# A mixture-of-experts kernel with the routing of its last two tiles reordered and its table of further groups built in three parts

### What is the reference?

```python
x = x + xattn(layernorm(x), ctx, ctx, mask, gamma, beta)    # 16 x 64 queries, 1601 keys, 512 wide
x = x + attn(layernorm(x), W_qkv, W_out)                    # 64 x 64 scores within a sequence
xf = layernorm(x).reshape(1024, 512)
top_v, top_i = top_k(xf @ router_w.T, 2)
routing_w = softmax(top_v)
for e in range(8):
    w_e = sum(where(top_i == e, routing_w, 0), axis=-1)
    out += gelu(xf @ w1[e].T) @ w2[e].T * w_e[:, None]      # 512 -> 2048 -> 512
x = x + out
```

### What does the change do?

The diff does five things. GpSimd no longer waits, between the sends of tile 6 and tile 7, for the writes of tile 6 to land, and does not announce them. VectorE writes tile 6's gates and positions ahead of tile 7's choice of experts, and TensorE ranks tile 6 ahead of tile 7's router. One weight block's low part is made by VectorE between `tops` and `copy_pt` of tile 7, and ScalarE makes the high parts of the two blocks ahead of tile 7's copies. The portions of identity turns are 22, 12 and 18 in place of 6, 16 and 12. The table of further groups is built in three parts, after chunks 5, 9 and 13 of the first window.

```diff
+COUNT_AT = (5, 9, 13)
...
-                    ("u", LAST), ("pt", LAST), ("xr", LAST - 1), ("out", LAST), ("logit", LAST - 1),
-                    ("xr", LAST), ("logit", LAST), ("rank", LAST - 1), ("rank", LAST)):
+                    ("xr", LAST), ("rank", LAST - 1), ("logit", LAST), ("rank", LAST)):
...
             def places_kept(t):
                 pool.wait_ge(sent, t * (16 * TOP_K))
-                if t < TILES:
+                if t < LAST:
                     pool.tensor_tensor(small[:, 40 + t:41 + t], small[:, 21:22], small[:, 21:22], ALU.add
                                        ).then_inc(places_free, 1)
             def send(t):
                 par = t % 2
-                if t >= 1:
+                if 1 <= t < LAST:
                     places_kept(t)
...
             turn_own_probs(LAST - 1)
-            keep_busy(6)
             turn_first(LAST)
...
             router(LAST - 1)
-            keep_busy(16)
+            keep_busy(22)
             turn_second(LAST)
+            keep_busy(12)
+            ranks(LAST - 1)
             router(LAST)
-            ranks(LAST - 1)
-            keep_busy(12)
+            keep_busy(18)
             ranks(LAST)
...
             act.wait_ge(pv_block, NBLK * TILES)
+            for j in range(2, 4):
+                split_high(STATIC[0], j)
             copy_fill("g", LAST, gT, shown=by_chunk)
             own_exps(LAST)
             copy_fill("u", LAST, uu)
             copy_fill("xr", LAST - 1, xrT, shown=by_chunk)
-            for j in range(2, 4):
-                split_high(STATIC[0], j)
             copy_fill("xr", LAST, xrT, shown=by_chunk)
...
             tops(LAST)
+            split_low(STATIC[0], 2)
             copy_pt(LAST)
             second_norm(LAST)
             route_first(LAST - 1)
-            route_first(LAST)
             gates(LAST - 1)
             route_second(LAST - 1)
+            route_first(LAST)
             gates(LAST)
             route_second(LAST)
...
-            def count_more():
+            def count_lots():
...
+            def count_steps():
...
+            def count_places():
...
-            for j in range(2, 4):
-                split_low(STATIC[0], j)
+            split_low(STATIC[0], 3)
...
                     low_h(w, c)
+                    if w.kind == 0 and c in COUNT_AT:
+                        (count_lots, count_steps, count_places)[COUNT_AT.index(c)]()
...
-                if w.kind == 0:
-                    count_more()
```

More of the change, by code:

```diff
@@ L1456, in _ @@
             own.then_next(dve.memset(key[:, 0:1], HUGE))
-            by_pair = [P, EXPERTS, EXPERTS]
+            by_pair, wide = [P, EXPERTS, EXPERTS], [P, MORE, EXPERTS]
             own.then_next(dve.tensor_tensor(pairs, key.unsqueeze(1).to_broadcast(by_pair),
@@ L1486, in count_more @@
                     own.then_next(dve.tensor_tensor(step[:, 0:EXPERTS - 1], of[:, 1:], of[:, 0:EXPERTS - 1], ALU.subtract))
-                wide = [P, MORE, EXPERTS]
                 own.then_next(dve.tensor_tensor(past, slot_no[:, 0:MORE, :],
```

### What does the profiler show before the change?

How to read it: one execution, slowest core, us unless ns; L and a number is a source line. 1 busy time by engine, 2 the same in 40 slices (tenths; PEclk the granted TensorE clock), 3 DMA queues, 4 the chain that set the end, 5 groups by cost and what they waited for, 6 DMA issues and landing times.

```text
span 793.1 us, 12354 instructions
## 1 busy us (share of the span) xinstructions
PE 749.5 (95%) x4808; PEld 563.3 (71%) x4808; DVE 433.1 (55%) x988; ACT 305.0 (38%) x508; POOL 152.3 (19%) x160
## 2 busy tenths in 40 slices
PE   5999999999999999986999899999999999999993
PEld 3443345454545453666999899999999998888882
DVE  4123367676767636863556554555556655566521
ACT  2031112132121212240555355556565665666620
POOL 2133030413313110105201111111310211120201
PEclk9999999999999999987999999999999999999997
DMA  9999999999999999411354454555755756574401
GB/s 339 402 421 388 420 383 387 406 380 420 388 420 385 420 418 405 164 40 35 98 199 149 131 163 183 176 177 186 190 187 173 223 192 214 208 238 167 125 1 27
DMA packets 35133, 198.85 MB, mean 251 GB/s; under 512 B 4540, under 2 KB 4924, under 8 KB 14080
## 3 DMA queue, kind: packets, MB, share of 16 engines
q1 hardware_dynamic: 29680, 187.81, 62.0%
q0 software_dynamic: 4672, 9.11, 6.2%
q10 hardware_dynamic: 720, 1.10, 0.5%
HBM read 188.16 MB, written 9.85 MB: 250 GB/s over the span
## 4 chain that ended last, share of the span: by engine, by line
PE 78%; DMA 7%; DVE 5%; issue 3%; SPq 2%; ACT 1%; POOL 1%; POOLq 0%; DVEq 0%; ACTq 0%
PE ps L758 8%; PE ps L799 8%; PE ps L999 8%; PE ps L1001 8%; PE ps L1000 8%; PE ps L1021 4%; PE ps L1023 4%; PE ps L1022 4%; PE ps L1029 4%; PE ps L1028 4%; PE ps L1030 4%; DMA arena<-in_w_out 3%; PE ps L831 3%; DMA arena<-in_ctx_turned 3%; PE ps L814 3%
## 5 line engine op out<-in xcount | busy, mean ns | idle before, releaser
L460 POOL TENSOR_TENSOR small<-small 128x1 f32<-128x1 f32 x64 | 23.2, 362 | 601.0 <-DVE yb_space L1537 197.3
L1001 PE MATMUL ps<-xT,low_a 128*128 128x288 f32 (+5 forms) x384 | 110.1, 287 | 0.0
L1185 ACT ACTIVATE hid<-ps 128x288 f32<-128x288 f32 (+5 forms) x128 | 50.7, 396 | 148.2 <-PE ps L1001 145.7
L1506 DVE TENSOR_TENSOR h_ring<-hid,h_ring 128x288 fp32r<-128x288 f32 (+5 forms) x128 | 55.6, 435 | 94.7 <-ACT h_ring L1190 91.7
L799 PE MATMUL ps<-arena 128*64 128x512 f32 (+1 forms) x416 | 94.5, 598 | 2.3 <-DMA arena<-in_ctx 1.6
L1391 DVE TENSOR_TENSOR low_a<-w_raw_a,high_b 128x2048 fp32r<-128x2048 f32 x32 | 73.2, 2291 | 36.9 <-ACT high_b L1125 35.5
L1078 ACT COPY arena<-ps 128x512 f32<-128x512 f32 (+2 forms) x93 | 43.8, 528 | 111.5 <-PE ps L733 56.2
L758 PE MATMUL ps<-arena 128*64 128x512 f32 x384 | 85.5, 596 | 0.8 <-DMA arena<-in_ctx_turned 0.6
L999 PE MATMUL ps<-xT,high_b 128*128 128x288 f32 (+5 forms) x256 | 74.9, 292 | 0.0
L1000 PE MATMUL ps<-xT,high_b 128*128 128x288 f32 (+5 forms) x256 | 73.4, 287 | 0.0
L1001 PEld LDWEIGHTS ps<-xT,low_a 128*128 128x128 f32 x384 | 72.4, 189 | 0.0
(11 more groups left out here) (196 smaller groups left out, 1628.5 us busy)
## 6 DMA issues: line engine op xcount, KB each, us to landing
arena<-in_ctx_turned SPq DMA_DIRECT2D x48, 1024.0 KB, 23.2
arena<-in_ctx SPq DMA_DIRECT2D x48, 1024.0 KB, 23.4
w_raw_a<-in_w SPq DMA_DIRECT2D x48, 1024.0 KB, 4.8
w_raw_b<-in_w SPq DMA_DIRECT2D x16, 1024.0 KB
arena<-in_mask SPq DMA_DIRECT2D x8, 800.5 KB, 26.7
arena<-in_w_qkv SPq DMA_DIRECT2D x3, 1024.0 KB, 9.8
arena<-in_ctx SPq DMA_DIRECT2D x16, 130.0 KB
out<-res SPq DMA_DIRECT2D x8, 256.0 KB, 22.0
```

What stands on the lines that cost most here:

```text
L1001: mm = pe.matmul(o, w_low[2 * f][:, cols], high[:, k, 0:w.width], start=False, stop=(k == KC - 1))
L1185: nc.scalar.activation(hid[:, c % 2, 0:w.width], bank(c % UP_BANKS)[:, 0:w.width], ACT.Gelu).then_inc(gelu_done, 1)
L1506: dve.tensor_tensor(h_ring[:, c % RING, 1, 0:w.width], hid[:, c % 2, 0:w.width], h_ring[:, c % RING, 0, 0:w.width].bitcast(F32), ALU.subtr ...
```

### What were the times without the change?

| what | value |
|---|---|
| time before, median of 3 | 795.22 us (795.01 to 797.36) |
| profiled execution: its own time, its span | 794.73 us, 793.1 us |
| mean granted TensorE clock | 0.981 of full |
| TensorE, VectorE, ScalarE, GpSimd busy | 749.5, 433.1, 305.0, 152.3 us |
| last position of tile 7 written by VectorE | 356.9 us after the start of the span |
| first matmul of the experts | 378.5 us after the start of the span |

### What was predicted before the run?

The routing, send, fetch and first-turn chain was taken to bound the kernel before the experts, TensorE within them. Savings of 5.5 + 0.3 + 4.7 = 10.5 us gave 784.7 us, between 782.0 and 788.0.

### Faster or slower?

New time over old: 0.9855, so faster.

The changed kernel takes 784.01 us (median of 4, 781.81 to 786.92) against 796.29 us of the kernel before, timed beside it (median of 4, 795.01 to 798.18). The ratio is 0.9855, with a 95% interval of 0.9831 to 0.9879: by the ratio 11.5 us faster, with 9.6 to 13.5 us as bounds (the medians differ by 12.3 us). The profiled execution took 783.22 us with a span of 781.5 us, 11.6 us less than the span before.

A forecast was written before the change was run, and what follows sets the result against it.

The forecast's parts named there:

- 5.5 us to the fetch: Routing, tile 7's last position to first window's fetch: 10.6 us falls to 5.1 us, saving about 5.5 us.
- 0.3 us in the first turns: First turns, between the fetch and the experts: a better TensorE clock may give 0.3 us.
- 4.7 us in the experts: Experts, second window's first chunks: table in three parts wins back 3.25 us of TensorE standstill and 1.5 us of slow clock.
- The strongest way to a slower kernel: First window: parts delay VectorE's chunks, TensorE stalls at each, identity turns hold back tile 7's rank: 798 us; slower 0.02.
- The halved clock behind a stall: Experts, behind the table's stall: TensorE at 0.50 of its clock for about 3 us, losing 1.5 us.
- 0.8 us of friction: Routing, tile 7's positions to the fetch: friction lifts the rebuilt 4.3 us to 5.1 us.
- up to 0.7 us of delay: Routing: tile 7's positions at 356.9 us, or up to 0.7 us later if tile 6's rank or tile 7's router is awaited.
- the early split: Routing, VectorE: the early split fits into a wait of VectorE and costs nothing.

### Why was the prediction right?

**The outcome and its causes.** The kernel became 11.5 us faster (ratio 0.9855, 0.9831 to 0.9879); 784.7 us between 782.0 and 788.0 had been forecast, and 784.01 us was measured. There are two causes. The experts start 7.2 us earlier, because GpSimd stands ready when the last tile's positions are written: from there to its fetch of the first window's list it takes 4.47 us in place of 10.6 us. And one stall of TensorE of 3.25 us with a slower clock behind it is gone, which is 4.4 us by the trace. The two are independent: with the table of further groups back in one piece the fetch did not move, and with the old order and the wait of GpSimd both put back the experts' part took 409.9 us, against 410.3 us in the changed kernel.

The forecast added up 5.5 us to the fetch, 0.3 us in the first turns and 4.7 us in the experts, 10.5 us in all. The traces show 6.25, 0.7 and 4.4 us, and 0.3 us that had come in ahead of the routing by chance. That the time itself came within 0.7 us of the forecast is partly luck: single executions of the changed kernel took 781.81 to 786.92 us.

**The table of further groups: forecast 4.7 us, right.** The forecast took 3.25 us of standstill and 1.5 us of halved clock from the rows behind the table. With the table alone put back in one piece, the kernel took 788.69 us in place of 784.01 us, and TensorE's wait of 3.25 us was back. The three parts, 3.2, 2.1 and 2.0 us long, delayed VectorE's chunk work in the first window little: the work right behind the three parts came 1.3, 0.3 and 0.0 us later than at the same place of the kernel before. TensorE uses that work two chunks later and never waited for it. The strongest way to a slower kernel, stalls at each part, did not occur: the only wait left in the experts' part is 0.3 us, and it had been there before. The halved clock behind a stall is the least sure term: it lasted about 3 us in two traces and about 6 us in a third, behind the same wait of 3.25 us. The Trainium skill says in "TensorE: Matmul & The Clock Gate", Part 1, that the clock has two levels, 1.2 and 2.4 GHz, and that the moment of its change varies from run to run. The traces agree (0.50 and 1.00, 3 and 6 us).

**The routing: forecast 5.5 us to the fetch, measured 6.25 us without the drift ahead of it.** Traces are compared here from the start of tile 7's last normalizing operation on VectorE, since what lies ahead of it drifts by up to 2.6 us between executions. The forecast read 10.6 us from tile 7's last position to the fetch, and rebuilt it as preparation, two issues and the landing, 4.3 us, plus 0.8 us of friction. It measured 4.47 us: the friction was not there. The rest of the difference is the position itself, which came at 9.2 us after tile 7's last normalizing operation in place of 9.3 us, where up to 0.7 us of delay had been allowed. The mechanism held; the allowance was too large.

**The clock in the first turns of the tokens' rows: forecast 0.3 us, measured 0.7 us, not shown to come from the change.** From the fetch to the first expert matmul it was 11.0 us before and 10.3 us after. The kernel with only the table put back in one piece, which does the same up to there as the changed one, took 11.0 us, and the others 10.0 to 11.2 us. So this term moves by more than its size between executions.

**What the forecast did not see: the parts of the routing overlap.** It said that the early split (one weight block's low part made by VectorE ahead of tile 7's routing and not behind it) costs nothing, and did not ask what it gives. Counted from tile 7's last normalizing operation, the fetch began at 19.9 us in the kernel before. With the early split alone in place (and the table's parts and 22 and 12 identity turns) it began at 17.5 us; with GpSimd's wait alone taken away at 15.8 us; with both at 15.8 us again; with the early split and the new order but the wait kept at 13.6 us; with all three at 13.6 us. So in the new order taking the wait away is worth nothing, since tile 6's writes land while VectorE still works on tile 7, while in the old order it is worth 4.1 us by itself and 1.7 us beside the early split. And the early split is worth 2.4 us with the wait and nothing without it. That these 2.4 us are the split's and not the identity turns' is read from the rows below, and was not tried by itself; nor was what the order does with the wait and without the early split.

**Why the split matters: GpSimd is shut out.** The rows of the kernel before, GpSimd and VectorE, show two small operations of GpSimd on 128x1 numbers, which took 0.19 us elsewhere, beside two splits merged in one row:

```profile
359.10 4.48 DVE L1391 TENSOR_TENSOR low_a<-w_raw_a,high_b 128x2048 fp32r<-128x2048 f32 x2
360.10 1.34 POOL L612 TENSOR_TENSOR small<-small 128x1 f32<-128x1 f32 x1 [1.91 <-DMA slots_m<-route]
361.39 2.25 POOL L460 TENSOR_TENSOR small<-small 128x1 f32<-128x1 f32 x1
```

A split takes 2.29 us, so the first of the two ended at 361.39 us and the second at 363.58 us. GpSimd's operations ended at 361.44 and 363.64 us, 0.05 and 0.06 us behind a split. With one split left beside GpSimd and the wait kept, the one operation took 1.69 us and ended 0.04 us behind the split, and the next took 0.19 us. The Trainium skill says in "SBUF — State Buffer", section "SBUF: two separate sides", that VectorE and GpSimd share a pair of ports which is an exclusive lock: whichever starts first has it for the whole instruction, and a VectorE operation with two SBUF inputs takes it against a GpSimd operation that reads SBUF. The rows agree: each of the three operations started beside a split that was already running (the second split of the merged row from about 361.3 us on, its end less 2.29 us) and ended 0.04 to 0.06 us behind it.

**What stays open.** The new portions of identity turns moved the experts' start by 1.5 us in one trace (25.5 against 24.0 us, counted from tile 7's last normalizing operation), with the clock at 0.52 in place of 1.00 behind tile 7's normalization, but the timed kernels stood at 783.94 and 784.01 us. Whether they help by more than 0.2% is not settled.

### What carries over to other kernels?

When the last of several like pieces gates the next stage, let the next-to-last leave while the last is still being computed, and the wait between them costs nothing, as here in the new order. Parts that hide the same idle time do not add up: undo them one by one and together before saying what each is worth. Small one-off work on an engine in the bottleneck's supply chain belongs into that engine's gaps, in pieces shorter than the lead it has, and away from a boundary where the lead is used up.

### What did the hardware show beyond that?

The issue of an indirect DMA on GpSimd is held up by VectorE's split like an operation, when the split is already running. Tile 7's second issue took 0.96 us elsewhere, 2.35 us in the kernel before with only GpSimd's wait taken away, and 2.37 us in the changed kernel with only the old order put back. In both it started about 0.75 us into a split and ended 0.8 us after that split did; where two splits stood back to back, the second did not hold it any longer. In the changed kernel the last issue started at 358.53 us and the split at 358.68 us: with a head start of 0.15 us the issue took its 0.96 us and the split its 2.28 us. The Trainium skill, in "SBUF — State Buffer", section "SBUF: two separate sides", describes starved DMA issues for VectorE's two-port mode and says that a `tensor_tensor` did not stall the DMA in a probe. Here a `tensor_tensor`, the float32 subtraction of two SBUF inputs, 2.3 us for 128x2048, did it, and the measurement decides.

It goes the other way too: an issue on GpSimd holds up a small cast on VectorE, in the changed kernel's chain as well. VectorE's cast to whole numbers of 128x2 values took 0.16 or 0.17 us alone and 0.37 to 0.39 us in the seven traces where it started 0.56 or 0.57 us into an issue; each time it ended 0.02 or 0.03 us ahead of the issue's end. Rows of the kernel before, where the cast is the one that writes tile 7's last position, then of the changed kernel, where it is an earlier one of tile 7, on the way to its positions:

```profile
355.93 0.98 POOL L624 DMA_INDIRECT slots_m<-route  x1 [0.48 <-issue]
356.49 0.39 DVE L1386 CAST route<-route 128x2 int32<-128x2 f32 x1
```

```profile
354.05 0.96 POOL L625 DMA_INDIRECT slots_m<-route  x1 [0.30 <-issue]
354.61 0.37 DVE L1371 CAST route<-route 128x2 int32<-128x2 f32 x1
```

With the identity turns in the old portions no such cast fell beside an issue, and all took 0.16 or 0.17 us. A cast that started about 0.25 us into an issue was not held up (0.17 us for 128x8 values, in two traces).
